# Projections of a whole batch from rounded parts in 512-column products, in an attention kernel

### Which function is being tuned?

```python
x = _L0_cond_ref(x, condB_theta, condB_phi)          # rotates pairs of features
emb = jax.nn.silu(_sin_emb(timestep)) @ W_ada + b_ada
scale, shift = jnp.split(emb[:, None, :], 2, axis=-1)
x = _ln(src) * (1.0 + scale) + shift
q = (x @ Wq + bq).reshape(B, S, N_HEAD, HEAD_DIM).transpose(0, 2, 1, 3)
k = (x @ Wk + bk).reshape(B, S, N_HEAD, HEAD_DIM).transpose(0, 2, 1, 3)
v = (x @ Wv + bv).reshape(B, S, N_HEAD, HEAD_DIM).transpose(0, 2, 1, 3)
scores = jnp.einsum('bhqd,bhkd->bhqk', q / math.sqrt(HEAD_DIM), k)
scores = scores + attention_bias
scores = jnp.where(src_mask, -jnp.inf, scores.astype(jnp.float32))
probs = jax.nn.softmax(scores, axis=-1).astype(v.dtype)
ctx = jnp.einsum('bhqk,bhkd->bhqd', probs, v)
ctx = ctx.transpose(0, 2, 1, 3).reshape(B, S, D)
x = x + (ctx @ Wo + bo)
h = _ln(x) * g2 + beta2
ff = _gelu2(h @ W1 + b1) @ W2 + b2
return x + ff
```

### What was edited?

Queries, keys and values are projected for a whole batch at a time. x is turned into one bank for 512 tokens, twice; ScalarE rounds it to fp32r and VectorE takes the remainder. The weights are split the same way at the start. A side (128 features of the queries or keys of all 512 tokens) is six products of 512 columns; V is two times twelve of 256. The four sides are split into bf16 parts one after the other, in place, in the order query 0, key 0, query 1, key 1, and the stores of a head group wait for its two sides alone. In mid-batch the turns, sides and values have other units, and the stores move from load steps 16 and 19 to 14 and 16. The raw weights lie in the place of V until they are split, and V is cleared after that; b2 is loaded later. At the start ScalarE's masks of the other batches come after all casts and cosines, and GpSimd's sine products no longer wait for the third remainder.

```diff
-TURN_AT = [16, 11, 11]
-VQ_AT = [19, 24, 29, 34]
-K_AT = [22, 27, 32, 37]
+TURN_AT = [[13, 16], [11, 19], [11, 19]]
+SIDE_AT = [22, 25, 28, 31]
+SIDES = [0, 2, 1, 3]
+V_AT = [34, 37]
+NFULL = 3
+NV = NT // 2
...
-STORE_AT, STACK_AT, STACK2_AT = [16, 19], 17, [7, 11]
+STORE_AT, STACK_AT, STACK2_AT = [14, 16], 17, [7, 11]
...
         def store_half(eng, side, half, done):
 
-            eng.wait_ge(rest2, NT)
-            eng.wait_ge(cast2, NT)
+            eng.wait_ge(rest2, 2)
+            eng.wait_ge(cast2, 2)
...
+        def first_rest(eng, s, m):
+
+            full = qk_full[:, s % NFULL, :]
             eng.wait_ge(cast1, s + 1)
...
+            eng.tensor_tensor(full, full, parts[:, 0, m, :], ALU.subtract).then_inc(rest1, 1)
+
+        def second_rest(eng, s, m):
 
             eng.wait_ge(rest1, s + 1)
             eng.wait_ge(cast2, s + 1)
...
+            eng.tensor_tensor(parts[:, 2, m, :], qk_full[:, s % NFULL, :], parts[:, 1, m, :], ALU.subtract).then_inc(rest2, 1)
...
             pool.wait_ge(minus_done, 3)
-            pool.wait_ge(rest2, NT - 1)
...
+            pool.wait_ge(w_split, 3)
+            pool.memset(V[:, :, :, :], 0.0).then_inc(ready, 1)
...
-            act.activation(w_qk[:, :, 0:D], w_qk[:, :, 0:D], ACT.Copy, scale=DH ** -0.5).then_inc(wscaled, 1)
+            act.activation(w_qk_parts[:, 0, :, 0:D], w_qk[:, :, 0:D], ACT.Copy, scale=DH ** -0.5).then_inc(w_rounded, 1)
+            act.activation(w_qk_parts[:, 0, :, D:2 * D], w_qk[:, :, D:2 * D], ACT.Copy).then_inc(w_rounded, 1)
+            act.activation(w_v_parts[:, 0, :, :], w_v[:, :, :], ACT.Copy).then_inc(w_rounded, 1)
...
+                act.activation(xT_high[:, c, :], bank[:, :], ACT.Copy).then_inc(xT_rounded, 1)
...
+            for c in range(NC):
+                round_xT(0, c, pair[c])
+            for n, m in enumerate(SIDES):
+                cast_first(n, m, 0, first=True)
+                cast_second(n, m)
+                if n == 1:
+                    store_half(act, 1, 0, stored_first)
                     cosines(1)
-                else:
-                    masks(1, NT + 2 * t - 2, NT + 2 * t)
-            store_half(act, 1, 0, stored_first)
             for b in range(2, B):
                 cosines(b)
-            masks(1, NT + 2 * NT - 2, TILES)
+            for t in range(NT, TILES, NT):
+                masks(1, t, t + NT)
...
+            def turn_x(n, c, bank):
+
+                for t in range(NT):
+                    mm = pe.transpose(bank[:, P * t:P * t + P], X[:, n * NT + t, P * c:P * c + P], ident)
+                mm.then_inc(x_turned, 1)
...
+            def project_side(m, bank):
...
+                    for i, j in PAIRS:
+                        mm = pe.matmul(bank[:, :], w_qk_parts[:, i, c, P * m:P * m + P], xT_part(j)[:, c, :],
+                                       start=(c == 0 and (i, j) == PAIRS[0]), stop=(c == NC - 1 and (i, j) == PAIRS[-1]))
+                mm.then_inc(qk_proj, 1)
+
+            def project_v(h, bank):
+
+                for t in range(2):
+                    at = P * (2 * h + t)
...
+                        for i, j in PAIRS:
+                            mm = pe.matmul(bank[:, D * t:D * t + D], xT_part(j)[:, c, at:at + P], w_v_parts[:, i, c, :],
+                                           start=(c == 0 and (i, j) == PAIRS[0]), stop=(c == NC - 1 and (i, j) == PAIRS[-1]))
                 mm.then_inc(v_proj, 1)
...
+            def split_xT(n, c, bank):
+                dve.wait_ge(xT_rounded, NC * n + c + 1)
+                dve.tensor_tensor(xT_low[:, c, :], bank[:, :], xT_high[:, c, :], ALU.subtract).then_inc(xT_out, 1)
+
+            def side_bias(s, m, bank):
+                dve.wait_ge(qk_proj, s + 1)
...
+                dve.tensor_scalar(qk_full[:, s % NFULL, :], bank[:, :], b_qk[:, m:m + 1], None, ALU.add).then_inc(qk_out, 1)
```

More of the change, by code:

```diff
@@ L139, in rotate_then_attend_then_feed_forward @@
         cst = sb("cst", [P, C_ALL])
-        w_qk = sb("w_qk", [P, NC, 2 * D])
-        w_v = sb("w_v", [P, NC, D])
+        w_qk_parts = sb("w_qk_parts", [P, 2, NC, 2 * D], F32R)
+        w_v_parts = sb("w_v_parts", [P, 2, NC, D], F32R)
         w_o = sb("w_o", [P, NC, D])
@@ L169, in rotate_then_attend_then_feed_forward @@
         ident_half = sb("ident_half", [P, P], BF16)
-        row_scale = sb("row_scale", [P, B, 2 * D])
         row_low = sb("row_low", [P, NSC])
+        row_scale_late = sb("row_scale_late", [P, B // 2, 2 * D])
+        conditioning = ExitStack()
+        row_scale_soon = sb("row_scale_soon", [P, B // 2, 2 * D], stack=conditioning)
+        conditioning.close()
+        xT_high = sb("xT_high", [P, NC, S], F32R)
         attention = ExitStack()
@@ L222, in rotate_then_attend_then_feed_forward @@
         w1_in = sem("w1_in")
+        b2_in = sem("b2_in")
         w2_in = sem("w2_in")
         bias_in = [[sem(f"bias_in{i}_{h}") for h in range(2)] for i in range(RING)]
-        stored = sem("stored")
+        stored = [sem(f"stored{i}") for i in range(2)]
         stacked = [sem(f"stacked{i}") for i in range(2)]
@@ L250, in rotate_then_attend_then_feed_forward @@
         x_turned = sem("x_turned")
+        xT_rounded = sem("xT_rounded")
         xT_out = sem("xT_out")
+        w_rounded = sem("w_rounded")
+        w_split = sem("w_split")
         qk_proj = sem("qk_proj")
@@ L302, in rotate_then_attend_then_feed_forward, with row_scale @@
         FREE_S, FREE_SC, FREE_P, FREE_C, FREE_R, FREE_1 = NSB, NSC, 2, 1, 2, 1
+        def row_scale(b):
+            return row_scale_soon[:, b:b + 1, :] if b < B // 2 else row_scale_late[:, b - B // 2:b - B // 2 + 1, :]
         def unit(u):
@@ L371, in stack @@
             through = [] if first else [(qk_done, b * UNITS + 16 * (g - 1))]
-            in_dram = [(stored_first if g == 0 else stored, 16 * len(STORES))] if first else [(stored, b * (32 * len(STORES)) + (16 if g == 0 else 32) * len(STORES))]
+            in_dram = [(stored_first if first and g == 0 else stored[g // 2], stored_before(b + 1))]
             await_all(eng, *through, *in_dram)
@@ L394, in store_parts @@
         def store_parts(eng, b, i):
+            eng.wait_ge(rest2, NT * b + 2 * i + 2)
+            eng.wait_ge(cast2, NT * b + 2 * i + 2)
             if i == 0:
-                eng.wait_ge(rest2, NT * (b + 1))
-                eng.wait_ge(cast2, NT * (b + 1))
-                if not isinstance(b, int) or b > 0:
+                if b > 0:
                     for j in range(2):
@@ L407, in store_parts @@
                 eng.dma_start(term_rows[m, :, lo:hi + 1:step, :],
-                              parts[:, part, m:m + 1, :].broadcast_to([P, n, S])).then_inc(stored, 16)
-        def first_rest(eng, s, t):
-            eng.wait_ge(qk_out, 2 * s + 2)
+                              parts[:, part, m:m + 1, :].broadcast_to([P, n, S])).then_inc(stored[i], 16)
+        def first_rest(eng, s, m):
+            full = qk_full[:, s % NFULL, :]
             eng.wait_ge(cast1, s + 1)
[L414 to L420, removed]
+            eng.tensor_tensor(full, full, parts[:, 0, m, :], ALU.subtract).then_inc(rest1, 1)
+        def second_rest(eng, s, m):
             eng.wait_ge(rest1, s + 1)
             eng.wait_ge(cast2, s + 1)
-            eng.tensor_tensor(parts[:, 2, :, P * t:P * t + P], qk_rest[:, t % 2, :, :], parts[:, 1, :, P * t:P * t + P],
-                              ALU.subtract).then_inc(rest2, 1)
+            eng.tensor_tensor(parts[:, 2, m, :], qk_full[:, s % NFULL, :], parts[:, 1, m, :], ALU.subtract).then_inc(rest2, 1)
         @block.sync
@@ L469, in _ @@
             for side in range(2):
-                store_half(sp, side, 1, stored)
+                store_half(sp, side, 1, stored[0])
             stack(sp, 0, 1, first=True)
@@ L473, in _ @@
             sp.dma_start(w_o[:, :, :], wo.rearrange("(c p) n -> p c n", p=P)).then_inc(rows_in, 16)
-            for v, row in ((bo, bo_row), (b2, b2_row)):
-                sp.dma_start(row[:, :], v.rearrange("(o n) -> o n", o=1).broadcast_to([P, D])).then_inc(rows_in, 16)
+            sp.dma_start(bo_row[:, :], bo.rearrange("(o n) -> o n", o=1).broadcast_to([P, D])).then_inc(rows_in, 16)
             sp.dma_start(b1_col[:, :], b1).then_inc(rows_in, 16)
@@ L478, in _ @@
             sp.dma_start(beta2_col[:, :], beta2).then_inc(rows_in, 16)
-            sp.wait_ge(stored, stored_before(1))
+            for i in range(2):
+                sp.wait_ge(stored[i], stored_before(1))
             def batch(b, last):
@@ L499, in _ @@
                 batch(b, b == B - 1)
-            sp.wait_ge(stored, stored_before(B))
+            for i in range(2):
+                sp.wait_ge(stored[i], stored_before(B))
             sp.dma_start(w1_raw[:, :, :], w1.rearrange("(c p) f -> p c f", p=P)).then_inc(w1_in, 16)
@@ L579, in _ @@
                     turn_sine(b, i)
+            pool.wait_ge(w_split, 3)
+            pool.memset(V[:, :, :, :], 0.0).then_inc(ready, 1)
+            pool.wait_ge(ready, 3)
```

(202 more changed lines are left out.)

72 lines of the change are left out of this document (23 added, 49 removed).

### Where does the old version spend its time?

The page is one execution under the profiler, slowest core; times in us unless marked ns, Lnnn a source line. Parts: engine busy times, 40 slices in busy tenths (PEclk is TensorE's granted clock), DMA queues, the critical chain, the costliest instruction groups (busy, mean ns, idle before and its releaser), DMA issues.

```text
span 502.2 us, 10365 instructions
## 1 busy us (share of the span) xinstructions
PE 446.0 (89%) x3518; PEld 338.9 (67%) x3518; DVE 342.4 (68%) x958; ACT 353.7 (70%) x609; POOL 286.4 (57%) x238
## 2 busy tenths in 40 slices
PE   2882999998979999899999999889997899999997
PEld 1560568766656876566687766666665589797987
DVE  5475876777857767786776789678988562626261
ACT  5264996789876668988666899779998371808070
POOL 2039193799997179999717999879740050202020
PEclk9997799999999999999999999999999799999999
DMA  7958899769997666999956699997932000101011
GB/s 239 355 220 188 225 299 315 231 205 314 336 319 235 192 205 207 294 347 301 307 191 203 203 291 335 305 325 249 348 127 84 1 0 2 43 0 42 1 42 43
DMA packets 71304, 102.60 MB, mean 204 GB/s; under 512 B 4566, under 2 KB 37846, under 8 KB 71254
## 3 DMA queue, kind: packets, MB, share of 16 engines
q1 hardware_dynamic: 70818, 101.56, 64.0%
q10 hardware_dynamic: 436, 0.39, 0.4%
HBM read 87.26 MB, written 14.68 MB: 203 GB/s over the span
## 4 chain that ended last, share of the span: by engine, by line
PE 57%; POOL 16%; DVE 9%; issue 8%; ACT 7%; DMA 2%; DVEq 0%; SPq 0%; ACTq 0%; POOLq 0%
PE bank_t L922 11%; PE bank_c L933 8%; POOL ring L535 8%; PE bank_s L907 6%; PE bank_t L1028 5%; PE bank_c L1044 5%; PE bank_m L1044 5%; PE bank_m L848 4%; ACT scores L708 3%; PE bank_m L962 3%; PE bank_m L855 2%; POOL scores L560 2%; PE bank_s L912 2%; DMA ring<-in_fside_Bx16xSxS 2%; PE bank_s L1028 2%
## 5 line engine op out<-in xcount | busy, mean ns | idle before, releaser
L1244 DVE CUSTOM_DVE_ANT_0 scores<-bank_s,ring 128x512 f32<-128x512 f32 x256 | 169.7, 685 | 63.6 <-PE bank_s L912 29.0
L708 ACT ACTIVATE scores<-scores,row_low 128x512 f32<-128x512 f32 x256 | 177.9, 721 | 43.3 <-DVE row_low L1244 41.1
L535 POOL TENSOR_TENSOR ring<-ring,mask_add 128x1024 f32<-128x1024 f32 x90 | 193.7, 2153 | 0.0
L922 PE MATMUL bank_t<-cst,scores 128*128 128x128 f32 x1024 | 154.7, 274 | 4.8 <-ACT probs L717 3.3
L922 PEld LDWEIGHTS bank_t<-cst,scores 128*128 128x128 f32 x1024 | 126.5, 142 | 40.8 <-ACT scores L708 9.1
L907 PE MATMUL bank_s<-stack_k,stack_q 96*128 96x512 bf16 x256 | 99.9, 390 | 18.9 <-DVE row_low L1244 9.7
L717 ACT ACTIVATE probs<-bank_t 128x512 f32<-128x512 f32 x160 | 93.8, 586 | 7.9 <-PE bank_t L922 7.9
L1254 DVE COPY probs<-bank_t 128x512 f32<-128x512 f32 x96 | 65.8, 686 | 1.2 <-PE bank_t L922 1.2
L933 PE MATMUL bank_c<-probs,V 128*32 128x256 f32 x1024 | 63.6, 390 | 3.0 <-DVE ctx_tok L1269 3.0
L1361 DVE TENSOR_TENSOR gT_parts<-g_now,gT_parts 128x512 fp32r<-128x512 f32 x32 | 23.7, 770 | 43.5 <-ACT gT_parts L788 43.3
L907 PEld LDWEIGHTS bank_s<-stack_k,stack_q 96*128 96x128 bf16 x256 | 25.1, 98 | 39.9 <-DVE row_low L1244 23.0
(11 more groups left out here) (132 smaller groups left out, 536.0 us busy)
## 6 DMA issues: line engine op xcount, KB each, us to landing
ring<-in_fside_Bx16xSxS SPq DMA_DIRECT2D x128, 512.0 KB, 6.6
stack_q<-term_rows SPq DMA_DIRECT2D x16, 384.0 KB, 4.4
stack_k<-term_rows SPq DMA_DIRECT2D x16, 384.0 KB, 6.0
term_rows<-parts SPq DMA_DIRECT2D x14, 384.0 KB, 5.3
term_rows<-parts SPq DMA_DIRECT2D x14, 256.0 KB, 5.1
term_rows<-parts SPq DMA_DIRECT2D x17, 128.0 KB, 4.9
probs<-in_x SPq DMA_DIRECT2D x4, 512.0 KB, 9.6
w_raw<-in_L_cond_W SPq DMA_DIRECT2D x2, 1024.0 KB, 6.8
```

Of the source, the lines that this page charges most:

```text
L535: pool.tensor_tensor(src, src, mask_add[:, bass.ds(b * NT + q, 2), :], ALU.add).then_inc(masked, 1)
L708: act.activation(scores[:, u % NSC, :], scores[:, u % NSC, :], ACT.Exp, scale=-1.0, bias=row_low[:, u % NSC:u % NSC + 1]).then_inc(exped, 1)
L922: mm = pe.transpose(t_bank(b, u)[:, P * k:P * k + P], scores[:, u % NSC, P * k:P * k + P], ident)
L1244: dve.tensor_tensor_reduce(out=scores[:, u % NSC, :], in0=s_bank(b, u)[:, :], in1=ring[:, slot_of(b, c), u % 4 // 2, u % 2, :], scale=-1.0 ...
```

### What were the times without the change?

| | |
|---|---|
| time, median of 3 | 501.62 us (501.29 to 501.94) |
| profiled execution, its span | 504.1 us, 502.2 us |
| busy: TensorE, VectorE, ScalarE, GpSimd | 446.0, 342.4, 353.7, 286.4 us |
| first score product starts at | 48.16 us |
| 62.9 to 145 us: TensorE, GpSimd busy, DMA share | 75.45, 71.47 of 82.1 us, 0.91 |
| 145 to 222 us: the same | 71.96, 59.35 of 77 us, 0.78 |
| 222 to 310 us: the same | 83.21, 70.17 of 88 us, 0.83 |
| 310 to 370 us (no projections): the same | 55.61, 49.89 of 60 us, 0.94 |

### What was predicted before the run?

The prediction took TensorE to bound the kernel in mid-batch. It summed 501.6 - 9 (mid-batch) - 6 (start) = 486.5 us, with a range of 479 to 494 us.

### Did it help?

The kernel now needs 2.6% more time.

The changed kernel takes 515.14 us (median of four, 513.33 to 515.48) beside 501.59 us before: the ratio is 1.0263, with a 95% interval of 1.0238 to 1.0288, so it is 13.6 us slower. The profiled execution is the fastest of the four (513.33 us, span 511.4 us), that of the kernel before is slower than its timed ones (504.1 us, span 502.2 us): the two traces lie 9.2 us apart, less than the medians.

What follows compares the result with a forecast made beforehand.

Steps and rivals of the forecast that it cites:

- 9 us off for mid-batch: Three batches projected in mid-attention: 4.0 us saved a batch, 12 us in all, of which 9 us was counted.
- so the next batch's projections lie on the path: Mid-batch, 145 to 222 us: TensorE, busy 72.0 of 77 us, bounds the kernel, so the projections set its time.
- The size of the saving: TensorE's projection products in mid-batch: 8.5 + 4.3 us before, 5.7 + 3.1 = 8.8 us after, 4.0 us less a batch.
- I count 6 us: At the start: two chains of cast and remainder suffice instead of four, ending near 31 us, some 6 us earlier.
- The contrary way that was named: Crowded units delay GpSimd's masks: each batch loses 4 us, the start gains only 6, about 508 us; chance of slower 0.05.
- its reason for that: First of three batches, 63 to 145 us: GpSimd busy 71.5 of 82 us, DMA share 0.91, so it may yield little.

### Why was the prediction wrong?

It forecast 486.5 us, 15 us faster, and the kernel became 13.6 us slower, outside the range of 479 to 494 us. The forecast took 9 us off for mid-batch and 6 us for the start (from 501.6 that is 486.6; the 486.5 is a slip of 0.1). In the two traces, counted from the first sum of one batch to that of the next (a sum is VectorE adding bias and mask to a unit's scores), the three batches with projections took 82.43, 89.93 and 86.15 us before and 86.62, 91.11 and 88.63 us after: 7.9 us more in place of 9 less. The first sum came 2.3 us later in place of 6 earlier.

**The main cause: VectorE reaches the copies out of the shared bank before they can run.** VectorE's program has each side's bias one unit behind the step in which TensorE makes the product. It has the remainder of the turned x in the same unit in which ScalarE rounds it, and ScalarE gets there only after that unit's exponential. When VectorE gets to either it stands, and the sums of later units, which do not need the result, stand behind it; TensorE's waits for those sums rose from 9.7 to 16.6 us. VectorE waited 12.9 us for the sides and 12.3 us for the rounded x, where its three waits for projections in mid-batch had been 10.7 us. In the kernel before, the bias of the queries and of V stood two units behind, not one, and in mid-batch VectorE copied the turned x itself, without ScalarE. With the remainder and the bias one unit later and nothing else changed, the time fell from 515.1 to 502.9 us: 12.3 us. The remainder alone gave 5.9 us and the bias alone 7.3 us.

**The step that failed first: "so the next batch's projections lie on the path".** TensorE was busy for 72.0 of 77 us in mid-batch (for 96% of units 12 to 48 of the second batch, which hold the projections), and the sum took it to stay the bound once it had less to do. In the changed kernel it is busy for 90% of those units, which take 54.70 us in place of 52.19. A busy share near one tells which engine bounds the old order of work; the change replaced that order, with whole-bank products instead of 128-token slices, and the reading did not carry over. What VectorE would wait for under the new unit numbers was not asked.

**The size of the saving was a little high.** It was put at 4.0 us a batch from the mean times of long runs of such products in the feed-forward. In mid-batch a side's six products took 6.58/4 = 1.65 us, not 6 x 0.237 = 1.42, and the whole saving on TensorE's products is 12.84 - 9.94 = 2.9 us. With the copies later and the two other edits told below, TensorE is busy for 96% of those units again, and they took 49.28 us, 2.9 us less than before the change: there the saving comes out.

**The start: "I count 6 us" failed behind the part that was right.** The forecast had the stores of the first head group leave some 6 us earlier, and they left 6.7 us earlier. But the first score also waits for all rows of scales (the modulation of the four batches), which VectorE makes after the second batch's rotation, and the change had put that rotation behind all sides. There ScalarE's store issues (2.86 us) and cosines (1.48 us) held the third cast, for which VectorE stood 4.97 us, and two of its sines took 2.37 and 2.78 us instead of 0.67 beside GpSimd's sums. The first sum came at 53.47 us, 2.3 us later than before. With cosines and sines put ahead of the casts it came at 45.73 us and the kernel took 507.3 us, 7.8 us less. The prediction had looked at the chain of casts and stores and had named ScalarE's masks and GpSimd's rotations as what might come next, but not VectorE's work.

**The contrary way that was named is real, but the smallest of the three.** It said that GpSimd's masks would fall behind the crowded remainders. They did: the remainder of the last side, ahead of the masks of unit 36, held VectorE for 2.35 us in the second batch and 7.1 us over three. With that remainder behind those masks the kernel took 509.95 us, 5.2 us less.

All three edits together give 492.6 us (490.0 to 496.5), 22.5 of the 28.6 us between forecast and measurement, and 1.7% below the kernel before: about 9 of the 15 us that were forecast. In that trace the first sum comes 4.6 us earlier than before the change, where 6 were forecast, and the three batches take 0.2, 4.5 and 1.2 us less, 5.9 where 9 were forecast; the first yields little, as the prediction thought, though its reason for that was not tried. So the forecast was right in kind for what the change could bring, too high in both terms, and wrong on the order in which it was put. Not all of this need be the change's own: whether later copies would help the kernel before as well, which stood 10.7 us at its own, was not tried.

Two losses stay open. With all three edits, units 12 to 48 of the first batch still take 1.6 us more than those of the second (50.88 and 49.28 us; 57.33 and 54.70 us in the change as it was made); a later turn in that batch was not tried. And units 36 to 48 of the second batch take 14.83 us, against 13.46 us before; TensorE's projections there grew from 1.06 to 1.66 us, and GpSimd is busy for the whole of these units in both, but what holds them was not tried.

### What carries over to other kernels?

When a change makes products larger and fewer, look at the engine that empties the bank, not only at the one that fills it: place each such copy in its program where the product is done, one step later rather than one too early, since in an engine's program a wait for side work holds the main work that stands behind it (here a sum stood 1.53 us for a bias that it did not need). Before pricing an earlier transfer, list everything that its first user waits for, and in which order each engine gets to those things. Price a saving on the busiest engine with the question who would bound next, and look for side work that stands ahead of main work in that engine's program.

### What did the runs show of the hardware that was not expected?

At the start, VectorE operations with two inputs in SBUF were held by GpSimd's sums of two SBUF tensors: two sines took 2.37 and 2.78 us beside two such sums that ran from 40.00 to 45.05 us, and the next two took 0.67 us each directly after. With the rotation ahead of the casts, VectorE ran rows of scales, which read one input from PSUM, beside the same two sums in 0.40 to 0.43 us each; beside an idle GpSimd they took 0.39 to 0.41 us. The hold is counted as busy time of VectorE, not as idle time, so no row of waits shows it; only the duration does.

The Trainium skill, page "SBUF — State Buffer", section "SBUF: two separate sides", says that a VectorE operation with two SBUF inputs and a GpSimd operation that reads SBUF take turns at a shared pair of ports, for whole instructions. The trace agrees: the two sums took 2.36 and 2.74 us, and each of the two sines lasted about as long as one of them, 3.5 to 4.2 times what it takes alone. In mid-batch VectorE's sums read one of their inputs from PSUM, and they take 685 ns on average, as in the kernel before, beside a GpSimd that is busy with masks.

Issuing three stores from ScalarE's queue took 2.86 us, during which ScalarE computed nothing and the next cast waited: by division about 0.95 us for each store.
